# Expert keys stored densely, similarities as two products on 64 rows each, by token tile

## What was changed

The keys are stored as 128 x 4 x 128 with no zeros: the first side's on partitions 0 to 63, the second's on 64 to 127. GpSimd's memset of them and its semaphore go. Each similarity is two products on 64 rows of the array with 128 moving columns, into two PSUM banks. All four query products come first, then the similarities by tile of 128 tokens; ScalarE's copies are of four heads each, and VectorE's searches go by token tile. The class token's scores are made in the same way, in two banks.

```diff
     def sync_keys(self, sp):
-        sp.wait_ge(self.keys_set, 1)
         for j in range(2):
-            sp.dma_start(self.KT[j * DK:(j + 1) * DK, :, j], self.keys[j]).then_inc(self.keys_loaded, 16)
+            sp.dma_start(self.KT[j * DK:(j + 1) * DK], self.keys[j]).then_inc(self.keys_loaded, 16)
...
-        def similarities(h):
-            pe.wait_ge(self.q_in, h + 1)
-            for y in range(TT):
-                pe.matmul(PS[:, 2 * y + h // 2, (h % 2) * 2 * NK:(h % 2 + 1) * 2 * NK], self.QF[:, h, y * P:(y + 1) * P],
-                          self.KT[:, h].rearrange("p j k -> p (j k)"), start=True, stop=True).then_inc(self.sims, 1)
+        def similarities(y):
+            for h in range(KH):
+                pe.wait_ge(self.q_in, h + 1)
+                for j in range(2):
+                    rows = slice(j * DK, (j + 1) * DK)
+                    last = pe.matmul(PS[:, 2 * y + j, h * NK:(h + 1) * NK], self.QF[rows, h, y * P:(y + 1) * P], self.KT[rows, h],
+                                     start=True, stop=True)
+            last.then_inc(self.sims, 1)
...
-        queries(0), queries(1), queries(2)
         for h in range(KH):
-            similarities(h)
-            if h + 3 < KH:
-                queries(h + 3)
+            queries(h)
+        for y in range(TT):
+            similarities(y)
...
         for h in range(KH):
-            last = pe.matmul(PS[:, self.G, 0:2 * NK], self.QCM[:, h], self.KT[:, h].rearrange("p j k -> p (j k)"),
-                             start=h == 0, stop=h == KH - 1)
+            for j in range(2):
+                rows = slice(j * DK, (j + 1) * DK)
+                last = pe.matmul(PS[:, self.G + j, 0:NK], self.QCM[rows, h], self.KT[rows, h], start=h == 0, stop=h == KH - 1)
...
-        def scores_in(pair):
-            act.wait_ge(self.sims, 2 * TT * (pair + 1))
-            for y in range(TT):
-                rows = PS[:, 2 * y + pair].rearrange("p (h j k) -> p h j k", h=2, j=2)
-                n = slice(y * KH + 2 * pair, y * KH + 2 * pair + 2)
-                act.copy(self.S1[:, n], rows[:, :, 0])
-                act.copy(self.S2[:, n], rows[:, :, 1]).then_inc(self.sims_in, 1)
+        def scores_in(y):
+            act.wait_ge(self.sims, y + 1)
+            n = slice(y * KH, (y + 1) * KH)
+            act.copy(self.S1[:, n], PS[:, 2 * y].rearrange("p (h k) -> p h k", h=KH))
+            act.copy(self.S2[:, n], PS[:, 2 * y + 1].rearrange("p (h k) -> p h k", h=KH)).then_inc(self.sims_in, 1)
...
-        for pair in range(KH // 2):
-            for y in range(TT):
-                dve.wait_ge(self.sims_in, pair * TT + y + 1)
-                tops(range(y * KH + 2 * pair, y * KH + 2 * pair + 2))
+        for y in range(TT):
+            dve.wait_ge(self.sims_in, y + 1)
+            tops(range(y * KH, (y + 1) * KH))
...
-    def gpsimd_set(self, pool):
-        pool.memset(self.KT[:, :, :, :], 0.0).then_inc(self.keys_set, 1)
...
-        keys_t = early("e_keys", [P, KH, 2, NK])
+        keys_t = early("e_keys", [P, KH, NK])
```

More of the change, by code:

```diff
@@ L1178, in __init__ @@
         self.WH, self.WL = (sb("e_w_" + n, [P, 2, TP], F32R) for n in ("high", "low"))
-        (self.keys_set, self.keys_loaded, self.q_done, self.q_in, self.class_q_set, self.class_q, self.sims, self.class_sims, self.sims_in,
+        (self.keys_loaded, self.q_done, self.q_in, self.class_q_set, self.class_q, self.sims, self.class_sims, self.sims_in,
          self.tops, self.firsts, self.cands, self.bests, self.taus, self.marked, self.even_up, self.picked, self.ext,
@@ L1182, in __init__ @@
          self.pool_chain, self.t_done, self.w_ready, self.w_high, self.w_low, self.out_done, self.added, self.stored) = core.sems("e_",
-            "keys_set keys_loaded q_done q_in class_q_set class_q sims class_sims sims_in tops firsts cands bests taus marked even_up "
+            "keys_loaded q_done q_in class_q_set class_q sims class_sims sims_in tops firsts cands bests taus marked even_up "
             "picked ext class_chain class_v gc_done gc_in silus act_sums dve_sums kept paired extended pool_chain t_done w_ready w_high w_low "
@@ L1379, in scalar @@
         second_half = lambda i: range(self.act_heads(i) * self.RG // 2, self.act_heads(i) * self.RG)
-        def scores_in(pair):
-            act.wait_ge(self.sims, 2 * TT * (pair + 1))
-            for y in range(TT):
-                rows = PS[:, 2 * y + pair].rearrange("p (h j k) -> p h j k", h=2, j=2)
-                n = slice(y * KH + 2 * pair, y * KH + 2 * pair + 2)
-                act.copy(self.S1[:, n], rows[:, :, 0])
-                act.copy(self.S2[:, n], rows[:, :, 1]).then_inc(self.sims_in, 1)
-        scores_in(0)
-        scores_in(1)
+        def scores_in(y):
[4 more added lines that the diff above has]
+        for y in range(TT):
+            scores_in(y)
         silu(0)
@@ L1394, in scalar @@
         act.copy(self.S1[:, self.CLS], PS[:, self.G, 0:NK])
-        act.copy(self.S2[:, self.CLS], PS[:, self.G, NK:2 * NK]).then_inc(self.sims_in, 1)
-        act.wait_ge(self.sims_in, 2 * TT)
+        act.copy(self.S2[:, self.CLS], PS[:, self.G + 1, 0:NK]).then_inc(self.sims_in, 1)
+        act.wait_ge(self.sims_in, TT)
         heads = [(i, range(h * self.RG, (h + 1) * self.RG)) for i in range(self.ITEMS_AHEAD) for h in range(self.act_heads(i))]
@@ L1447, in thresholds @@
             dve.wait_ge(self.taus, done)
-        for pair in range(KH // 2):
-            for y in range(TT):
-                dve.wait_ge(self.sims_in, pair * TT + y + 1)
-                tops(range(y * KH + 2 * pair, y * KH + 2 * pair + 2))
-        dve.wait_ge(self.tops, 2 * TT)
+        for y in range(TT):
+            dve.wait_ge(self.sims_in, y + 1)
+            tops(range(y * KH, (y + 1) * KH))
+        dve.wait_ge(self.tops, TT)
         thresholds(range(0, self.CLS), 1)
@@ L1496, in vector @@
         choose_inner(0)
-        dve.wait_ge(self.sims_in, 2 * TT + 1)
+        dve.wait_ge(self.sims_in, TT + 1)
         tops(range(self.CLS, LISTS))
-        dve.wait_ge(self.tops, 2 * TT + 1)
+        dve.wait_ge(self.tops, TT + 1)
         thresholds(range(self.CLS, LISTS), 2)
@@ L1649, in _ @@
                 attention.gpsimd_set(pool)
-                experts.gpsimd_set(pool)
                 down.bring(pool, range(down.SLOTS))
```

## The computation

```python
# x: 257 tokens (256 and a class token) x 512 per image, normalised
H, K, DK, NK = 4, 8, 64, 128
q = (x @ Wq).reshape(b, t, H, 2, DK)
q1, q2 = (q[..., 0, :], q[..., 1, :])
sim1 = jnp.einsum('bthd,hkd->bthk', q1, keys[:, :, 0, :])
sim2 = jnp.einsum('bthd,hkd->bthk', q2, keys[:, :, 1, :])
s1, i1 = jax.lax.top_k(sim1, K)
s2, i2 = jax.lax.top_k(sim2, K)
all_scores = s1[..., :, None] + s2[..., None, :]     # 64 pairs, the best 8 are kept
# index i1 * 128 + i2 into e_down and e_up (4096 rows)
out = einsum(silu(einsum(x, w_down)) * relu(final_scores), w_up)
```

## The kernel as it stood

| | before |
|---|---|
| median of 3 runs | 324.09 us |
| the profiled execution: its own time | 322.18 us |
| its span, slowest core (all cores 318.6 to 320.6) | 320.6 us |
| PE busy | 297.0 us, 93% |
| PEld busy | 276.9 us, 86% |
| DVE busy | 236.6 us, 74% |
| ACT busy | 214.8 us, 67% |
| POOL busy | 56.8 us, 18% |
| instructions | 7549 |

### Profiler output for the unedited kernel

How to read it: one execution, slowest core, us unless ns; L and a number is a source line. 1 busy time by engine, 2 the same in 40 slices (tenths; PEclk the granted TensorE clock), 3 DMA queues, 4 the chain that set the end, 5 groups by cost and what they waited for, 6 DMA issues and landing times.

```text
span 320.6 us, 7549 instructions; the slowest of 8 cores (318.6 to 320.6 us)
## 1 busy us (share of the span) xinstructions
PE 297.0 (93%) x2354; PEld 276.9 (86%) x2354; DVE 236.6 (74%) x543; ACT 214.8 (67%) x557; POOL 56.8 (18%) x86
## 2 busy tenths in 40 slices
PE   3898997979999999988999989999999999998993
PEld 3777787868899999888999989999999999986893
DVE  3979798667866666636566577699999989888362
ACT  1497767467688877645765255998999988981100
POOL 4012005200333233101120000103533512000000
PEclk9999999999999999999999999999999999999998
DMA  7959200745799999905877400506799998322402
GB/s 182 311 166 152 47 2 2 175 157 135 182 254 241 272 243 257 268 30 139 199 225 213 147 3 0 133 0 126 158 242 212 214 204 163 111 89 67 131 2 66
DMA packets 18582, 47.44 MB, mean 148 GB/s; under 512 B 2032, under 2 KB 3312, under 8 KB 18416
## 3 DMA queue, kind: packets, MB, share of 16 engines
q0 software_dynamic: 10368, 21.17, 33.1%
q1 hardware_dynamic: 8176, 25.79, 25.5%
HBM read 46.43 MB, written 0.53 MB: 146 GB/s over the span
## 4 chain that ended last, share of the span: by engine, by line
PE 72%; DVE 13%; issue 7%; ACT 5%; DMA 1%; DVEq 0%; ACTq 0%
PE psum L95 44%; PE psum L1292 14%; PE psum L1311 4%; DVE m_z L376 2%; PE psum L1076 1%; DVE tokens L524 1%; DMA m_inputs<-mix 1%; PE psum L1256 1%; PE psum L714 1%; DVE w_low L206 1%; ACT t_exp L890 1%; PE psum L612 1%; ACT e_v L1373 1%; PE psum L707 1%; DVE n_centred L723 1%
## 5 line engine op out<-in xcount | busy, mean ns | idle before, releaser
L1373 ACT ACTIVATE e_v<-e_second,e_first 128x128 f32<-128x128 f32 x224 | 68.8, 399 | 0.0
L1292 PE MATMUL psum<-e_w,w_raw 128*128 128x258 f32 x224 | 53.4, 381 | 0.0
L95 PE MATMUL psum<-x_high,w_high 128*128 128x258 f32 x176 | 50.7, 288 | 1.0 <-DVE w_low L206 1.0
L247 POOL DMA_DIRECT2D d_low<-down_rows x32 | 28.0, 876 | 132.9 <-ACT d_low L241 130.6
L1463 DVE SCALAR_TENSOR_TENSOR e_v<-e_v,e_tau 128x512 f32<-128x512 f32 x64 | 46.3, 745 | 6.9 <-ACT e_v L1373 6.7
L206 DVE TENSOR_TENSOR w_low<-w_raw,w_high 128x1024 fp32r<-128x1024 f32 x31 | 37.9, 1225 | 17.0 <-ACT w_high L201 17.0
L95 PE MATMUL psum<-x_low,w_high 128*128 128x258 f32 x176 | 49.8, 283 | 0.0
L95 PE MATMUL psum<-x_high,w_low 128*128 128x258 f32 x176 | 49.5, 281 | 0.0
L201 ACT CAST w_high<-w_raw 128x1024 fp32r<-128x1024 f32 x31 | 32.5, 1050 | 22.8 <-DMA w_raw<-weights 13.6
L1292 PEld LDWEIGHTS psum<-e_w,w_raw 128*128 128x128 f32 x224 | 40.4, 190 | 4.6
L95 PE MATMUL psum<-x_high,d_high 128*128 128x258 f32 x128 | 39.9, 311 | 0.0
(11 more groups left out here) (239 smaller groups left out, 663.5 us busy)
## 6 DMA issues: line engine op xcount, KB each, us to landing
w_raw<-weights SPq DMA_DIRECT2D x47, 512.0 KB, 5.5
d_high<-down_rows POOLq DMA_DIRECT2D x32, 256.0 KB, 7.2
d_low<-down_rows POOLq DMA_DIRECT2D x32, 256.0 KB, 6.9
w_high<-weights POOLq DMA_DIRECT2D x3, 512.0 KB, 8.9
w_low<-weights POOLq DMA_DIRECT2D x3, 512.0 KB, 7.4
m_steps<-steps POOLq DMA_DIRECT2D x1, 1024.0 KB, 9.0
out<-tokens SPq DMA_DIRECT2D x4, 129.0 KB, 3.1
m_inputs<-mix SPq DMA_DIRECT2D x1, 259.0 KB, 3.5
```

The costliest lines, as they stand in the source:

```text
L95: last = pe.matmul(out, w, v, start=start and n == 1, stop=stop and n == 3 * len(terms))
L247: pool.dma_start(self.L[:, c % self.SLOTS], self.source[c], accum_op=ALU.add).then_inc(self.lows[c % self.IN_FLIGHT], 16)
L1292: last = pe.matmul(o, stream.raw(u, part, f), self.WF[:, c % self.WS], start=start, stop=stop)
L1373: made = act.activation(self.V[:, i % self.VS, h, r], self.S2[:, y * KH + h], ACT.Identity, bias=self.S1[:, y * KH + h, rg * self.RG + r:r ...
```

## Forecast, written ahead of the run

The prediction took TensorE to bound the kernel where the change acts. Similarities and class token stay at 5.2 us without overlap; a likeliest saving of 0.5 us, weighed between nothing and 2.6 us, gave 323.6 us, range 320.6 to 325.8.

## On the chip

The kernel needs nearly the same time, 0.43% less.

The changed kernel takes 320.95 us (median of 11 runs, 320.74 to 321.47), the kernel before 322.21 us by its 11 runs. The ratio is 0.9957, interval 0.9942 to 0.9971: 1.4 us less by the ratio (1.3 by the medians), small but clear of the noise. One of the 11 executions before was a slow one (351.56 us), which the ratio leaves out.

What follows compares the result with a forecast made beforehand.

Steps and rivals of the forecast that it cites:

- TensorE bounds this stretch: Through the similarities TensorE's chain of waits runs without a gap; afterwards its only notable wait is 1.5 us for VectorE.
- half the columns and twice the records: Similarities and class token: 48 records of 128 columns at 0.109 us make 5.2 us, nothing saved unless the halves overlap.
- 0.5 us as the likeliest saving: Similarities and class token on TensorE: likeliest 0.5 us less than before; partial overlap of some tenths of a us.
- no overlap: Similarities and class token: products on the two 64-row halves don't overlap, total stays 5.2 us, nothing saved.
- full overlap: Similarities and class token: the two 64-row halves overlap in weight load and product, saving 2.6 us; chance a quarter.
- strongest way to slower: Similarities and class token: array empties between halves, 48 records at 0.284 us make 13.6 us, 8.4 us more, 332.5 us.
- the order costs little: Queries first, then token tiles: VectorE's scaling follows at once, covered by six products of the first token tile.
- memset and later copies don't matter: Memset is far ahead of the keys' use; ScalarE's first copies come about 0.5 us later, TensorE not waiting until the end.
- The base: Whole kernel: the time before, from which the likeliest 0.5 us was taken off to give 323.6 us.

## Afterwards

### Why the prediction missed

The main cause of the gain: TensorE runs two neighbouring products at the same time when one uses the first 64 rows of the array and the other the last 64. A 128-column f32 record then costs 0.056 us of TensorE's time, against 0.112 us on the full array, and the trace shows the two starting 6 to 7 ns apart. With the same short products on all 128 rows the kernel took 1.0016 of the time before, and with the 64-row products ordered one half after the other 1.0011, where the change measured 0.9957. The Trainium skill, page "TensorE: Matmul & The Clock Gate", section "Why this matters for your kernels", says that products whose operands lie in distinct row groups run concurrently. The trace agrees, with a factor of two for two halves.

Point by point:

- The prediction said that TensorE bounds this stretch, so that its cost there is what counts: right. From the first query product to the first of the products that turn the gates TensorE needed 29.69 us in place of 31.32, and from there to the last addition 96.40 in place of 96.39, so nothing was given back later.
- It said that half the columns and twice the records at the 0.109 us of the gate-turning products make 5.2 us as before, so that nothing is saved without overlap: right. With the same short products on the full array they measured 3.57 + 1.78 = 5.35 us.
- It then took 0.5 us as the likeliest saving, between no overlap (nothing saved) and full overlap (2.6 us, a quarter of a chance): this is the step that failed, and the term that was mis-sized. The overlap is full, 48 x 0.056 = 2.7 us in place of 5.2, and what is left of it after the cost of the next point is 1.63 us in TensorE's stretch and 1.4 us in the kernel's time, nearly three times the 0.5. The 0.5 was a weighing of cases and not worked out from a row.
- What its full-overlap case left out: the price of going to 64-row products and back, 0.4 us a visit, half of it seen on the full-array records behind. The change makes two visits, one for the similarities and one for the class token, 0.8 us, so 5.2 - 2.7 - 0.8 = 1.7 us, and the trace shows 1.63. With the class token's products moved directly behind the similarities (one visit), their 16 records fell from 1.09 to 0.89 us; with them spread over four places (five visits), each group of four records cost 0.42 us. The Trainium skill, page "TensorEngine Tiling (Array Packing)", section Tiling Modes, says that a change of tiling mode drains the engine. The trace agrees that the change costs time, 0.4 us for one change and back; that this time is a drain can't be seen in it.
- Its strongest way to slower was that the array empties between the halves, with each record at 0.284 us, 332.5 us in all: this didn't happen. Time is lost at each change between 128 and 64 rows and not between the halves, so 0.8 us and not 8.4.
- It said that the order costs little, and that memset and later copies don't matter: right within 0.1%. The new order alone left the old costs of 3.45 and 1.73 us, with a ratio of 1.0014; the 64-row products in the old order kept most of the gain, 0.9963, with one visit more. VectorE's first search waited 1.4 us for its scores in place of 0.6, and TensorE didn't wait for it.
- The base: 323.6 us was counted from a median of 324.09 us of three runs. Eleven runs of the same kernel give 322.21, so 1.9 us of the distance in absolute time is the base and not the change.

The prediction also overlooked a row that bears on the step that failed. The kernel before has no products on 64 rows, but it has others that use a part of the array: the column sums of its attention, f32 products of 257 columns of which four neighbours use four different quarters of the array's columns. The length of one group of 8 records (core 0), and the form of all 64 (core 1), both of the kernel before:

```profile
96.31 0.57 PE psum L1076 x8
```

```profile
L1076 PE MATMUL psum<-t_exp,t_row_inverse x64: 377/380/405, 78.7 to 135.0; 128*32 128x257 f32 x64
```

That is 0.07 us a record, where one of 256 columns cost 0.216 on the full array. In the group that starts at 96.4 us on core 1 four records start 6 to 7 ns apart and the next four 0.22 us behind. The full-array records around are held up: the first record of the group starts 0.21 us after the one ahead of it, and the first two behind start 0.22 us apart, both in place of 0.12. So neighbours on different parts of the array ran together, with a cost at both ends. These were quarters of the columns and not halves of the rows, so the row makes full overlap likely and doesn't prove it.

What stays open: the three forms without a gain (the short products on the full array, one half after the other, the new order alone) have ratios of 1.001 though their stretch is within 0.25 us of before. All three have the new order, so it may cost some 0.3 us outside the stretch, but that isn't shown. The spans of the eight cores say that little of it lies in the mean core: the median over the executions of their mean is 319.96 us before, 320.11 with the new order alone and 319.96 with one half after the other. The time at which the stretch starts varies by more than a microsecond between the cores of one execution, and no run isolated what that adds to the slowest core. Open too is whether the halves overlap when both write to one PSUM bank: every 64-row form here used two.

### What to carry to other kernels

A product with a contraction of 64 or less, or a block-diagonal one, is worth splitting over the two row halves if neighbours in program order take turns between halves. The two halves wrote to different PSUM banks here. The same products grouped by half gave nothing. Keep such products together, since each trip from the full array and back cost 0.4 us, but look first at what the group that is moved had been hiding: moving the class token's products together with the similarities saved the 0.4 us and exposed about 1.1 us of ScalarE's table load and first silu.

### What the runs showed of the hardware

- Two row halves with a weight load for every product overlap completely: 0.056 us a record against 0.112, two records starting 6 to 7 ns apart. So the weight loads overlap too, though each load's record is still 187 ns long.
- A change from the full array to 64-row products and back costs 0.4 us, in two places: 0.2 us with the 64-row records and 0.2 us on the first full-array ones behind (12 records in 1.65 us in place of 1.45).
- Products on different quarters of the columns overlap too: 8 records of 257 columns in 0.57 us in the kernel before.
- On one half, products one after the other cost the full array's price: their records start 112 ns apart, as on 128 rows. With the class token's products ordered one half after the other, 16 records took 1.64 us, which is 0.2 + 13 x 0.112 with three pairs overlapped around the change of half.
